# A decoder's second self-attention: where TensorE's product with the values stands in each slot

### What does this kernel compute?

```python
HEADS, DH = 16, 64                    # attention width 1024
q = split_heads(x @ Wq + bq)          # 16 x 16 x 256 x 64
k = split_heads(x @ Wk + bk)
v = split_heads(x @ Wv + bv)
p = softmax(q @ k.T / sqrt(DH))       # 256 x 256 for each batch and head
out = merge_heads(p @ v) @ Wo + bo    # 256 x 256 for each batch
```

### What was edited?

In `batch` of TensorE's list `attend` moves from behind the loop over the side products to ahead of it. The lists of the other engines, the semaphores, the buffers and the work stay as they are.

```diff
@@ -1716,10 +1716,10 @@
                         if turning:
                             turn(*turning, 0)
                             turn(*turning, 1)
+                        if attending:
+                            attend(*attending)
                         for i, kind, number, ahead in pieces:
                             piece(i, kind, number, b + ahead, b, q)
-                        if attending:
-                            attend(*attending)
```

### What did one profiled run look like?

One profiled execution on the slowest core, in us unless ns is written; L12 is line 12 of the kernel. 1 busy time (PEld: TensorE's weight loads), 2 busy tenths in 40 slices (PEclk: granted clock), 3 DMA queues, 4 the chain that ended last, 5 costly groups with the idle time before them and its releaser, 6 DMA issues. The chain is left out here.

```text
span 2812.1 us, 59712 instructions
## 1 busy us (share of the span) xinstructions
PE 2504.9 (89%) x20091; PEld 2103.0 (75%) x20091; DVE 2053.7 (73%) x4565; ACT 1468.7 (52%) x3416; POOL 1043.3 (37%) x1561
## 2 busy tenths in 40 slices
PE   7987899999966999999579999999999679999477
PEld 5865788888765999999568888888887666666323
DVE  4884898889737777777568888888876658877345
ACT  3542333433433777777355555555554337777044
POOL 2330544544411111111155555555543103434455
PEclk9988999999977999999789999999999889999569
DMA  7012000000175656665300000000000564332532
GB/s 259 0 32 90 1 1 0 0 0 0 61 268 214 222 220 224 220 216 202 107 16 15 11 14 9 13 10 11 11 1 1 160 202 133 113 102 70 190 102 73
DMA packets 146681, 252.76 MB, mean 90 GB/s; under 512 B 20903, under 2 KB 120200, under 8 KB 134480
## 3 DMA queue, kind: packets, MB, share of 16 engines
q1 hardware_dynamic: 129632, 201.38, 21.3%
q0 software_dynamic: 11936, 31.27, 3.7%
q10 hardware_dynamic: 4944, 17.96, 1.6%
HBM read 187.73 MB, written 64.91 MB: 90 GB/s over the span
## 5 line engine op out<-in xcount | busy, mean ns | idle before, releaser
L1734 ACT ACTIVATE a_prob<-a_s_ps,a_ntop 128x256 f32<-128x256 f32 x512 | 235.7, 473 | 304.3 <-DVE a_ntop L1819 304.3
L1787 POOL TENSOR_TENSOR a_prob<-a_prob,a_rden 128x1024 f32<-128x1024 f32 x128 | 242.5, 1895 | 305.3 <-DVE a_rden L1824 305.3
L3251 POOL DMA_INDIRECT e0x_xg<-token_rows,e_order x78 | 75.2, 964 | 386.8 <-PE e0x_t_ps L3298 343.5
L1312 ACT ACTIVATE x0b_sq<-x0b_f 128x1024 f32<-128x1024 f32 x64 | 67.8, 1060 | 274.0 <-DVE x0b_f L1386 273.9
L2524 DVE TENSOR_REDUCE x1a_top<-x1a_s_ps 128x4 f32<-128x1024 f32 x128 | 155.3, 1223 | 55.2 <-PE x1a_s_ps L2348 50.2
L2449 ACT ACTIVATE x1a_prob<-x1a_s_ps,x1a_mask_now 128x512 f32<-128x512 f32 x256 | 162.5, 691 | 56.0 <-PE x1a_s_ps L2367 54.8
L1819 DVE TENSOR_REDUCE a_ntop<-a_s_ps 128x4 f32<-128x1024 f32 x128 | 156.1, 1220 | 38.9 <-PE a_s_ps L1657 38.7
L68 PE MATMUL e0x_up_ps<-e0x_xT_high,e0x_up_w_high 128*128 128x256 f32 x624 | 180.6, 289 | 1.5 <-DVE e0x_up_w_low L3378 1.5
L68 PE MATMUL e0x_up_ps<-e0x_xT_low,e0x_up_w_high 128*128 128x256 f32 x624 | 177.3, 284 | 0.0
L68 PE MATMUL e0x_up_ps<-e0x_xT_high,e0x_up_w_low 128*128 128x256 f32 x624 | 177.3, 284 | 0.0
L68 PE MATMUL e0x_y_ps<-e0x_down_w_high,e0x_hT_low 128*128 128x256 f32 x624 | 176.6, 283 | 0.0
(11 more groups left out here) (647 smaller groups left out, 8672.3 us busy)
## 6 DMA issues: line engine op xcount, KB each, us to landing
e0x_up_raw<-up_rows SPq DMA_DIRECT2D x39, 1024.0 KB, 4.8
e0x_down_raw<-down_rows SPq DMA_DIRECT2D x39, 1024.0 KB, 5.6
x_qk<-head_rows SPq DMA_DIRECT2D x384, 64.0 KB
head_rows<-x1p_rows_out SPq DMA_DIRECT2D x32, 512.0 KB, 3.8
expert_weights<-in_L_ffn_expert_w_dram SPq DMA_DIRECT2D x5, 2048.0 KB, 18.0
sorted_results<-e0x_y SPq DMA_DIRECT2D x39, 256.0 KB, 2.1
down_rows<-e0w_downT ACTq DMA_DIRECT2D x8, 1024.0 KB, 7.1
sorted_tokens<-unsent SPq DMA_DIRECT2D x12, 518.0 KB, 14.1
```

The costliest lines, as they stand in the source:

```text
L1734: last = act.activation(prob[:, h % RING, n, t, :], s_ps[:, n, t * SEQ:(t + 1) * SEQ], ACT.Exp, bias=ntop[:, h % RING, n, t:t + 1], accum_ ...
L1787: last = pool.tensor_tensor(p, p, scale_of, ALU.mult)
```

### What were the times without the change?

| | before |
|---|---|
| median of 3 runs | 2811.13 us |
| profiled execution, its own time | 2814.16 us |
| profiled execution, span | 2812.1 us |
| TensorE matmul busy | 2504.9 us (89%) |
| VectorE busy | 2053.7 us (73%) |
| ScalarE busy | 1468.7 us (52%) |
| GpSimd busy | 1043.3 us (37%) |
| score products of the stage, first to last start | 1423.2 to 2161.2 us |

### Faster or slower?

Run time went up by 1.4%.

| | before | after |
|---|---|---|
| median of the runs (their number) | 2809.68 us (4) | 2841.43 us (4) |
| ratio, with its 95% interval | | 1.0136 (1.0106 to 1.0166) |
| profiled execution, its own time | 2814.16 us | 2849.98 us |
| profiled execution, span | 2812.1 us | 2848.2 us |
| score products of the stage, first to last start | 738.0 us | 771.1 us |

The change costs about 32 us by the medians, which is 1.1% and lies inside the interval of the ratio; 2827 us, from 2818 to 2837, had been forecast. The last row of the table shows that the profiled executions differ by 33.1 us inside the stage of the change.

What follows compares the result with a forecast made beforehand. The prediction took TensorE to bound the stage of the change. It summed 2811 us before, 15 us for slot 6's late W and 1 us for changed neighbours to 2827 us, range 2818 to 2837.

Steps and rivals of the forecast that it cites:

- TensorE bounds the stage, and the change fills no idle time: Whole stage: TensorE busy 45.74 of 46.00 us, semaphore waits 4.1 us over 700 us, so nothing idle to fill.
- The forecast's main term: Slots 6 to 7, 14 batch boundaries and the tail: W ends 1.02 us later, delaying maximum, exponents, scores; 15 us.
- In other slots the next maximum was said to have room: Most slots: ScalarE is still at exponents when a side product ends, so its drain starts no later.
- Changed neighbours among TensorE's groups: Each of 128 slots: changed neighbours among the four kinds of product add 0 to 0.05 us; 1 us in sum.
- The rival forecast, 2801 us: Scores' weight load: half its 0.43 us idle vanishes in 128 slots, 26 us off; faster by over 0.2%, chance 0.06.

### Why the kernel lost 32 us where 16 were forecast

**The main cause.** The changed order costs TensorE, which has no time to spare here, in two ways of like size. The product with the values occupies TensorE in another shape (rows x columns of the array, 128*64) than the transposes and the side products, both 128*128. It now stands between these two, so the engine changes its shape once more in every slot, the work on one pair of heads, and that costs 0.19 us. And the side products end 1.02 us later, which in two slots of eight is too late for VectorE's next maxima, so that TensorE stands for the exponents. With the product put ahead of the transposes as well, so that the additional change is gone and the late side products stay, the stage took 757.2 us instead of 771.1: the change of shape is worth 14 us net. With, besides, slots 2 and 6 in their old order, it took 736.9 us, and 738.0 before the change: the late side products are worth 20 us. Together that makes 34 us for the 33.1 measured in the stage, as the last kernel's stage is 1.1 us shorter than that of before.

**TensorE bounds the stage, and the change fills no idle time.** Right. It was busy 45.74 of 46 us. The kernel that has the product ahead of the side products in six slots, at no cost, takes 1.0011 (0.9983 to 1.0039) of the time before; so nothing was gained where nothing was lost.

**The forecast's main term: slot 6's late W (half of the output product of the batch before) delays VectorE and with it slot 7's maximum, 15 us.** The mechanism was right, and the size nearly. VectorE waited 1.16 us for W instead of 0.17, and slot 7 grew from 4.41 to 5.28 us, 0.87 instead of 1.02: 14 x 0.87 = 12 us over 14 batches. Ten of them grew by 0.94 us, as their maximum moved by 0.95 (from 1.02 to 1.97 us after the scores). The other four, two at either end, grew by 0.70 us: there VectorE had waited 0.20 to 0.22 us for the scores before this maximum, so the border had some room, which the forecast had read from one batch only. With slots 3 and 6 alone in the new order slot 7 took 5.28 us; with those two alone in the old one, 4.55 us.

**In other slots the next maximum was said to have room.** Wrong. I looked for room between a slot and the next one only. Slot 2 ends with a C (keys and queries of a pair), whose bank VectorE empties, and it then normalises the next x, both ahead of slot 3's maximum. That maximum starts 2.42 us after the scores instead of 1.79. Slot 3 itself still has room, so nothing shows there; slot 4 has none, as its maximum and its exponents stand behind `take_out`, which copies the last pair's output out of PSUM and waits for what ScalarE has left from slot 3. The kernel before showed it: of its waits at the scores (4.1 us in 13 times), which the prediction placed in no slot, ten with 2.5 us stand at the end of slot 4, and the other three in the first two batches. The step cost 0.55 us a batch in the kernel with the product ahead of the transposes (slot 4 took 6.55 us instead of 6.00), 14 x 0.55 = 8 us. My second theory, that slot 3's own side products did it, fell too: with slots 3 and 6 put back slot 4 took 6.55 us, and 5.93 us with these two moved alone.

**Changed neighbours among TensorE's groups were put at 1 us.** Wrong, and the largest miss: it is 14 us net. I allowed 0 to 0.05 us in a slot, from no row, for three borders that the steady slots of the kernel before do not have. In the traces TensorE loses 0.14 to 0.20 us (medians, by the pair) wherever one group of products follows another of a different shape, and 0.01 us at most where the shape stays. The kernel before shows it too, with 0.15 us at each of the borders from scores to transposes and from V (a part of the values) to the product with the values, 0.20 from there to the scores, and 0.00 from transposes to a side product. In slot 1 these losses rose from 0.50 to 0.70 us, and the slot from 5.75 to 5.94. The kernel before has three changes in a slot: scores in 64*128, transposes and side products in 128*128, the product with the values in 128*64, and back to the scores. The changed kernel has four, as the product stands between the two groups of 128*128. With the product ahead of the transposes there are three again, and slots 1 and 2 took 5.75 us. With the product widened to 128*128 the borders on both sides of it cost 0.00 us instead of 0.14 and 0.20. It is not a wait: with the product's semaphore waits moved ahead of the transposes it still began 1.02 us after the first of them. Over a batch it is 0.92 us net (49.13 against 48.22 us), less than 8 x 0.19, as in slots 4 and 7 it shortens the wait that follows.

The Trainium skill, on the page "TensorEngine Tiling (Array Packing)", under "Key Properties", says that changing the tiling mode, as distinct from the tile, drains TensorE. The traces agree, by the losses of 0.14 to 0.20 us at a change and 0.01 us at most without one. The weight loads show it too: from the transposes to a side product, in one shape, the next load starts as early as the last transpose (both at 1846.79), and from the transposes to the product with the values only with its matmul, 0.20 us after the last transpose (1810.32 against 1810.12).

**The rival forecast, 2801 us**, was that the idle of the weight load behind the product with the values would vanish. It did not: it moved with the product, from the scores' load to the side products' (38.9 us in 101 times), and the product held the engine for 1.02 us on either side.

### What carries over to other kernels?

On an engine that is busy all the time the order of its groups has a price of its own: list the pairs of neighbours before and after, and look each one up in the trace, above all where the array's shape changes; a pair that the trace doesn't have is a term of unknown size and not a zero. Count what a border costs to the second start of the next group, as its first start alone misled by 0.08 us here. Groups of one shape are best kept together. Then follow a delay further than to the next step: a slot can pass on a late maximum without losing anything, and the one after it pays. A wait in the list of waits has to be placed in its slot before anything is built on it.

### What did the runs show of the hardware?

A change of shape between two groups of products or transposes cost 0.14 to 0.20 us at a granted clock of 1.00, whichever of the shapes 64*128, 128*64 and 128*128 they were. Between groups of one shape, from transposes to side products and from one side product to the next, it was 0.01 us at most.

The idle of the weight load in front of a group ("issue", 0.17 to 0.39 us) stood, in this stage, only where the shape changed, but it is no measure of the time lost. In front of the product with the values it was 0.17 us behind transposes and 0.37 us behind a V (a part of the values), with 0.14 and 0.15 us lost.

The product with the values held the engine for 1.02 us in the shape 128*64 and for 1.54 us in 128*128, with the same count of instructions and of rows. In 128*64 the instructions start in pairs 0.01 us apart, and the pairs 0.22 us apart; in 128*128 each single instruction starts 0.22 us after the one before. Instructions that run two at a time agree with two halves of the array side by side; the records do not name the half. The weight loads took 137 ns in the one and 190 ns in the other, and no run tells what share of the difference is theirs.
